# The forward transform's column modes in eight pieces, and half of the input loads issued by ScalarE

## The chip, the cores and the metric

The kernel runs on one core of a Trainium2 chip. The metric is the device time of one execution, in microseconds (us), from the first to the last instruction with the small launch overhead around it. Lower is better.

## What is computed

Two residual convolution layers on an image batch x of shape (8, 32, 512, 512) in float32. Only the start of the first layer matters for this change: its normalization needs the mean and variance of every group of channels, and its convolution needs the lowest 32 by 32 Fourier modes of every image.

```
def _gn(v, G=16, eps=1e-5):
    g = v.reshape(B_, G, C_ // G, H_, W_)
    m = jnp.mean(g, axis=(2, 3, 4), keepdims=True)
    s = jnp.var(g, axis=(2, 3, 4), keepdims=True)
    return ((g - m) / jnp.sqrt(s + eps)).reshape(v.shape)

# layer 0: a convolution in Fourier space that keeps 32 x 32 modes
x_ft = jnp.fft.rfftn(x, axes=(-2, -1))
out_modes = jnp.einsum('bcij,oijc->boij', x_ft[:, :, :m1, :m2], Wc[:, :m1, :m2, :])
x = x + irfftn(out_ft with out_modes in its low corner)      # input: _gn(x)
# layer 1: a 5 x 5 convolution with reflected borders
x = x + _L1_conv_ref(_gn(x), L1_conv_weight)
```

## The kernel before

The program is a row of blocks, and every engine has to be through with a block before any of them starts the next. The first block (called the first stage here) reads all of x once: 268.4 MB (8 x 32 x 512 x 512 x 4 bytes). The change touches this block alone. After it come the mixing of the modes, and then the long part that makes both layers' outputs and reads x again.

In the first stage a sample (one of 8 images with 32 channels) is cut into 16 pairs of channels. A pair is one load of 2 MB into one of four buffers (`x_pair`, `LOADS = 4`). Two engines read each buffer. VectorE runs 8 `bn_stats` on it (statistics for the normalization). TensorE multiplies it by a cosine and sine basis along the image's height (`row_modes`, result `z_ps`), ScalarE copies that to SBUF (`copy_z`), TensorE transposes the previous pair's copy (`transpose`, result `t_ps`), and ScalarE copies the transposed tile to `zt` (`copy_t`). When the 16 pairs of a sample are in `zt`, TensorE multiplies them by the basis along the width (`column_modes`, result `m_ps`, 64 matmuls in the program, which the profile lists as 128 records, since each float32 matmul is two), and ScalarE copies the sample's modes out (`copy_m`).

The order is written by hand in loops: each engine runs a hardware loop of 4 rounds, one round being two samples (32 pairs, `u`). Column modes of the round's first sample (`s = 0`) stand in one block after the row modes and the transposes of pair 17 of the round; those of the second (`s = 1`) stand at the round's end, behind the last pair's transposes. SyncE's queue issues every load: it waits until both readers of a buffer are through (`z_done` from TensorE, `bn_done` from VectorE), and then issues the load of the pair four later. `zt` and `m_ps` have two halves, one for each sample of a round.

Of the kernel before, what the change touches and what calls it, by code (L numbers as in the profile page):

```python
# [27 lines left out]
P = 128  # L28
C = 32
M1 = 32  # L30
M2 = 32
KB = P // C
KI = M1 // KB
# [75 lines left out]
def two_conv_layers(nc, x, coeff_re, coeff_im, proj, weight, dft_h, dft_w, idft_h, idft_w, mats,  # L109
                    ident, out):  # L110
    B, _, H, W = x.shape
    HW = H * W
    HB, WB = H // P, W // P
    Q = H // (2 * STRIPS)
    GPS = C // 2
# [5 lines left out]
    with top:  # L121
        def sem(name):
            return top.enter_context(nc.semaphore(name))
# [29 lines left out]
        with pa:  # L153
            def sb(name, shape, dt=F32):
                return pa.enter_context(nc.sbuf_tensor(name, shape, dt))

            LOADS = 4
            PAIRS = 2 * GPS
            x_pair = sb("x_pair", [P, LOADS, 2, HB * W])
            basis_h = sb("basis_h", [P, HB, 2 * M1])  # L160
            basis_w = sb("basis_w", [P, WB, 2, 2 * M2])
            z = sb("z", [P, 2, W])
            zt = sb("zt", [P, 2, WB, 2 * M1, C])
# [16 lines left out]
            xa = x.rearrange("b (g i) (p j) w -> b g p i (j w)", i=2, j=HB)  # L180
            NCONST = 3 * 16

            with nc.Block() as block:
                @block.sync
                def _(sp):
                    sp.dma_start(basis_h[:], dft_h).then_inc(const_in, 16)
                    sp.dma_start(basis_w[:], dft_w).then_inc(const_in, 16)
                    sp.dma_start(mat[:], mats).then_inc(const_in, 16)
                    for n in range(LOADS):
                        sp.dma_start(x_pair[:, n], xa[0, n]).then_inc(x_in[n], 16)  # L190

# [9 lines left out]
                    if B > 2:  # L201
                        with sp.Fori(0, B // 2 - 1) as i:
                            refill(i, PAIRS)
                    refill(B // 2 - 1, PAIRS - LOADS)

                @block.tensor
                def _(pe):
                    pe.wait_ge(const_in, NCONST)

                    def row_modes(i, u):  # L210
                        pe.wait_ge(x_in[u % LOADS], i * (16 * PAIRS // LOADS) + 16 * (u // LOADS + 1))
                        for j in range(HB):
                            for ch in range(2):
                                last = nc.tensor.matmul(  # L214
                                    z_ps[u % 2][64 * ch:64 * ch + 64], basis_h[:, j],
                                    x_pair[:, u % LOADS, ch, j * W:(j + 1) * W],
                                    start=(j == 0), stop=(j == HB - 1))
                        last.then_inc(z_done, 1)

                    def transpose(i, u):  # L220
                        pe.wait_ge(z_copied, i * PAIRS + u + 1)
                        if u >= 2:
                            pe.wait_ge(t_copied, i * PAIRS + u - 1)
                        for k in range(WB):
                            last = nc.tensor.transpose(t_ps[u % 2][:, k], z[:, u % 2, k * P:(k + 1) * P],
                                                       mat[:, IDENT])
                        last.then_inc(t_done, 1)

                    def column_modes(i, s):

                        pe.wait_ge(t_copied, i * PAIRS + GPS * (s + 1))
                        for ki in range(KI):
                            for n in range(2 * WB):
                                k, ri = n // 2, n % 2
                                m = (ki * 2 + ri) * KB
                                last = nc.tensor.matmul(
                                    m_ps[s][:, ki * 2 * M2:(ki + 1) * 2 * M2],
                                    zt[:, s, k, m:m + KB, :], basis_w[:, k, ri],
                                    start=(n == 0), stop=(n == 2 * WB - 1))
                        last.then_inc(m_done, 1)  # L240
# [12 lines left out]
                def _(act):  # L253
                    def copy_z(i, u):
                        act.wait_ge(z_done, i * PAIRS + u + 1)
                        nc.scalar.copy(z[:, u % 2], z_ps[u % 2][:]).then_inc(z_copied, 1)  # L256

                    def copy_t(i, u):
                        act.wait_ge(t_done, i * PAIRS + u + 1)
                        g = u % GPS  # L260
                        nc.scalar.copy(
                            zt[:, u // GPS, :, :, 2 * g:2 * g + 2].rearrange("p k m c -> p (k m) c"),
                            t_ps[u % 2][:].rearrange("p k (c m) -> p k m c", c=2)).then_inc(t_copied, 1)

                    def copy_m(i, s):
                        act.wait_ge(m_done, i * 2 + s + 1)

                        nc.scalar.copy(modes_x[:, i * 2 + s], m_ps[s][:])
# [12 lines left out]
                def _(dve):  # L281
# [504 lines left out]
        with pc:  # L786
# [8 lines left out]
            PAIRS = Q // 2 + 1  # L795
# [11 lines left out]
            row_modes = sb("row_modes", [P, 2, KB, C, HALF + 1])  # L807
# [753 lines left out]
```

## Time and profile before

| | us |
|---|---|
| median of 3 runs | 4539.13 |
| lowest and highest of them | 4528.98, 4559.7 |
| the profiled execution's own time | 4545.43 |
| its span, first to last instruction | 4543.5 |
| first stage within it (first instruction of the next stage) | 743.65 |

The profiled execution is 6.3 us above the median, within the spread of the runs. The span is 1.9 us shorter than the time of the same execution. The first stage is a sixth of the span. Busy times over the whole span say little about it, so views of the trace that are cut to the first 744 us are what to read.

### The profile page before, as it was taken

What the parts mean: (1) busy time and instruction counts of PE and PEld (TensorE: products, weight loads), DVE (VectorE), ACT (ScalarE), POOL (GpSimd) and SP (SyncE); (2) the same over time, 40 slices, a digit from 0 to 9 for tenths busy, and PEclk for the clock granted to TensorE, in tenths of its full rate; (3) what the DMA queues carried; (4) which work ended last, traced back from release to release, by engine and by line L of the source; (5) the groups of instructions that cost most, each with busy time, mean ns of one, the idle gap of its engine ahead of it and who ended that gap; (6) DMA issues with size and microseconds to landing.
All of it is one profiled execution on the core that took longest, in us unless ns stands there. A gap on an engine that the chain in (4) does not pass through costs nothing.

```text
span 4543.5 us, 155643 instructions
## 1 busy us (share of the span) xinstructions
PE 4236.2 (93%) x60178; PEld 2157.6 (47%) x60178; DVE 4228.5 (93%) x4126; ACT 2128.6 (47%) x3574; POOL 1110.0 (24%) x638
## 2 busy tenths in 40 slices
PE   7999997379999999999999999999999999999999
PEld 3444444234444444444444444444444445444445
DVE  8897886879999999999999999999999999999998
ACT  1222221255555555555555555555555555555554
POOL 0000100022222232222222222322222222323322
PEclk9998996589999999999999999999999999999999
DMA  9898894246666666666666666665666566666665
GB/s 410 361 396 343 365 397 152 74 108 153 155 147 151 156 152 150 148 158 152 150 150 155 155 147 151 154 157 144 155 153 156 146 151 156 152 160 150 156 158 125
DMA packets 372635, 830.41 MB, mean 183 GB/s; under 512 B 70144, under 2 KB 71424, under 8 KB 339328
## 3 DMA queue, kind: packets, MB, share of 16 engines
q1 hardware_dynamic: 372352, 826.53, 64.5%
q8 instruction: 191, 3.13, 0.3%
q14 instruction: 92, 0.75, 0.0%
HBM read 554.66 MB, written 271.58 MB: 182 GB/s over the span
## 4 chain that ended last, share of the span: by engine, by line
DVE 35%; issue 21%; PE 11%; ACT 4%; POOL 3%; SPq 2%; DVEq 1%; ACTq 1%; DMA 1%; POOLq 0%
DVE e_ring L1399 11%; DVE x_ring L1384 10%; PE acc L1090 9%; DVE y L1426 4%; ACT split L1238 4%; DVE y L1434 3%; POOL point L1050 3%; DVE split L1417 2%; PE area L1105 2%; DVE point L1412 1%; DVE point L1404 1%; SPq L949 1%; DVE y L1440 1%; SPq L966 1%; DVE y_src L1344 1%
## 5 line engine op out<-in xcount | busy, mean ns | idle before, releaser
L1090 PE MATMUL acc<-split,taps 64*64 64x512 f16 x43104 | 2579.3, 377 | 52.7 <-DVE y L1426 30.1
L1090 PEld LDWEIGHTS acc<-split,taps 64*64 64x64 f16 x43104 | 1298.5, 106 | 1247.8 <-issue 272.9
L1238 ACT ACTIVATE split<-point,cur 128x1032 f16<-128x1032 f32 (+1 forms) x872 | 985.8, 1136 | 764.7 <-POOL point L1050 742.1
L1417 DVE SCALAR_TENSOR_TENSOR split<-point,cur,split 128x1032 f16<-128x1032 f32 (+1 forms) x872 | 1109.7, 1277 | 108.3 <-ACT split L1238 106.9
L291 DVE BATCH_NORM_STATS2 bn<-x_pair 128x6 f32<-128x512 f32 x1024 | 620.1, 679 | 96.4 <-DMA x_pair<-x 86.1
L1038 POOL TENSOR_TENSOR point<-x_ring 128x1032 f32<-128x1032 f32 (+1 forms) x176 | 412.5, 2344 | 1056.6 <-DVE e_ring L1399 856.5
L1384 DVE SCALAR_TENSOR_TENSOR x_ring<-area,cur,x_ring 128x1024 f32<-128x1024 f32 x520 | 650.0, 1276 | 7.6 <-PE area L1105 5.3
L1399 DVE SCALAR_TENSOR_TENSOR e_ring<-x_ring 128x2064 f32<-128x2064 f32 (+2 forms) x353 | 634.5, 1798 | 0.0
L1105 PE MATMUL area<-cols,staged 64*128 64x512 f32 x2080 | 551.2, 632 | 72.3 <-issue 39.3
L1090 PE MATMUL acc<-split,center 64*64 64x512 f16 x8256 | 592.7, 379 | 0.0
L1038 POOL TENSOR_TENSOR point<-e_ring 128x1032 f32<-128x1032 f32 (+1 forms) x176 | 411.1, 2336 | 734.2 <-DVE split L1417 734.2
L214 PE MATMUL z_ps<-x_pair,basis_h 128*64 128x512 f32 x2048 | 471.9, 604 | 59.8 <-DMA x_pair<-x 56.3
L1264 ACT ACTIVATE y<-acc,cur,unscale 128x1024 f32<-128x1024 f32 (+1 forms) x176 | 212.0, 1205 | 581.5 <-PE acc L1090 581.5
L1050 POOL TENSOR_TENSOR point<-e_ring 128x516 f32<-128x516 f32 x176 | 235.3, 1337 | 925.4 <-DVE split L1417 916.0
L1090 PEld LDWEIGHTS acc<-split,center 64*64 64x64 f16 x8256 | 257.5, 107 | 204.8 <-issue 2.4
L1105 PEld LDWEIGHTS area<-cols,staged 64*128 64x128 f32 x2080 | 184.9, 187 | 300.1 <-issue 300.1
L1245 ACT ACTIVATE triple<-acc,cur,unscale 128x1024 f32<-128x1024 f32 (+1 forms) x176 | 212.0, 1205 | 213.7 <-DVE y L1426 196.1
L256 ACT COPY z<-z_ps 128x512 f32<-128x512 f32 x128 | 75.1, 586 | 501.7 <-PE z_ps L214 501.7
L214 PEld LDWEIGHTS z_ps<-x_pair,basis_h 128*64 128x64 f32 x2048 | 137.3, 138 | 309.7 <-issue 237.2
L1426 DVE SCALAR_TENSOR_TENSOR y<-acc,unscale,triple 128x1024 f32<-128x1024 f32 (+1 forms) x176 | 223.8, 1271 | 5.1 <-issue 2.9
L1440 DVE SCALAR_TENSOR_TENSOR y<-acc,unscale,y 128x1024 f32<-128x1024 f32 x168 | 213.7, 1272 | 15.0 <-PE acc L1090 15.0
L1412 DVE TENSOR_TENSOR point<-e_ring 128x1032 f32<-128x1032 f32 x168 | 222.4, 1324 | 0.0
(144 smaller groups left out, 2340.4 us busy)
## 6 DMA issues: line engine op xcount, KB each, us to landing
x_ring<-x SPq DMA_DIRECT2D x2056, 128.0 KB, 2.6
x_pair<-x SPq DMA_DIRECT2D x128, 2048.0 KB, 14.8
result<-y SPq DMA_DIRECT2D x2048, 128.0 KB, 2.4
coeff_raw<-coeff_re SPq DMA_DIRECT2D x32, 128.0 KB, 2.7
coeff_raw<-coeff_im SPq DMA_DIRECT2D x32, 128.0 KB, 2.9
x_ring<-x SPq DMA_DIRECT2D x48, 64.0 KB, 2.3
modes_store<-modes_y SPq DMA_DIRECT2D x1, 2048.0 KB, 6.3
y_modes<-modes_store SPq DMA_DIRECT2D x8, 256.0 KB, 3.1
```

Source lines behind the costliest of these rows:

```text
L214: last = nc.tensor.matmul(z_ps[u % 2][64 * ch:64 * ch + 64], basis_h[:, j], x_pair[:, u % LOADS, ch, j * W:(j + 1) * W], start=(j == 0), s ...
L291: last = nc.vector.bn_stats(bn[:, s, 2 * g + ch, j], x_pair[:, u % LOADS, ch, j * W:(j + 1) * W])
L1038: nc.gpsimd.tensor_tensor(point_of(ch, k), a, b, ALU.subtract).then_inc(pt_ready[k], 1)
L1050: nc.gpsimd.tensor_tensor(point[:, Q_, 0], one(e_ring, u, 2), one(e_ring, u, 1), ALU.subtract).then_inc(pt_ready[Q_], 1)
L1090: last = nc.tensor.matmul(bank[2 * C * c:2 * C * (c + 1), s], lhs, split[rows, k, g_part, c, a:a + W], start=first and a == 0 and n == 0, ...
L1105: last = nc.tensor.matmul(area[1 if p.c % 3 == 2 else 0][:, j], staged[half, p.c % 3], cols[half], start=True, stop=True)
L1238: nc.scalar.activation(half(ch, k, 0), point_of(ch, k), ACT.Copy, scale=cur[:, ch.par, GAIN:GAIN + 1]).then_inc(hi_ready[k], 1)
L1384: nc.vector.scalar_tensor_tensor(rows, area[1 if p.c % 3 == 2 else 0][:], cur[:, p.par, ALPHA:ALPHA + 1], rows, ALU.mult, ALU.add).then_in ...
L1399: nc.vector.scalar_tensor_tensor(e_ring[:, here], x_ring[:, here], -2.0, x_ring[:, there], ALU.mult, ALU.add).then_inc(e_ready, 2 if also ...
L1412: nc.vector.tensor_tensor(point_of(v, I_), two(e_ring, v, 3), two(e_ring, v, 1), ALU.subtract).then_inc(pt_ready[I_], 1)
L1417: nc.vector.scalar_tensor_tensor(half(ch, k, 1), point_of(ch, k), cur[:, ch.par, GAIN:GAIN + 1], half(ch, k, 0), ALU.mult, ALU.subtract).t ...
L1426: nc.vector.scalar_tensor_tensor(wide(v, y2[:, v.um % 2]).rearrange("p s w -> p (s w)"), wide(v, acc[v.um % 2][:]).rearrange("p s w -> p ( ...
```

## The change

Three things change in the first stage, and nothing outside it.

- `column_modes` of a sample is cut into 8 pieces of 8 matmuls (16 records in the profile), one for each `ki`. The pieces stand behind pairs 1, 3, 5, 7, 9, 11, 13 and 14 of the next sample (`COLUMN_TURNS`). The last sample's 8 pieces stand together behind its last transposes.
- The loops are by sample: sample 0 is written out, then 3 rounds of samples 1 and 2, 3 and 4, 5 and 6, then sample 7 is written out (`in_turn`). VectorE's and GpSimd's loops are as before. A sample's last transposes now stand behind the next sample's first row modes.
- The loads that refill the buffers of odd pairs are issued from ScalarE's queue, behind `copy_t` of the pair before, with the same two waits. SyncE issues those of even pairs, and the first four loads as before.

```diff
+            COLUMN_TURNS = (1, 3, 5, 7, 9, 11, 13, 14)
+            def in_turn(eng, sample):
+                sample(0, 0)
+                if B > 2:
+                    with eng.Fori(0, B // 2 - 1) as i:
+                        sample(i * 2 + 1, 1)
+                        sample(i * 2 + 2, 0)
+                sample(B - 1, 1)
+            def refill(eng, n, g):
+                if isinstance(n, int) and n == B - 1 and g >= GPS - LOADS:
+                    return
+                eng.wait_ge(z_done, n * GPS + g + 1)
+                eng.wait_ge(bn_done, n * GPS + g + 1)
+                v = g + LOADS
+                eng.dma_start(x_pair[:, g % LOADS],
+                              xa[n + v // GPS, v % GPS]).then_inc(x_in[g % LOADS], 16)
...
-                    def refill(i, count):
-                        for u in range(count):
-                            sp.wait_ge(z_done, i * PAIRS + u + 1)
-                            sp.wait_ge(bn_done, i * PAIRS + u + 1)
-                            v = u + LOADS
-                            sp.dma_start(x_pair[:, u % LOADS],
-                                         xa[i * 2 + v // GPS, v % GPS]).then_inc(x_in[u % LOADS], 16)
+                    def sample(n, s):
+                        for g in range(0, GPS, 2):
+                            refill(sp, n, g)
...
-                    with pe.Fori(0, B // 2) as i:
-                        for u in range(PAIRS):
-                            row_modes(i, u)
-                            if u:
-                                transpose(i, u - 1)
-                            if u == GPS + 1:
-                                column_modes(i, 0)
-                        transpose(i, PAIRS - 1)
-                        column_modes(i, 1)
+                    def column_modes(n, s, ki):
+                        if ki == 0:
+                            pe.wait_ge(t_copied, n * GPS + GPS)
+                        for t in range(2 * WB):
...
+                        if ki == KI - 1:
+                            last.then_inc(m_done, 1)
+                    def sample(n, s):
+                        for g in range(GPS):
+                            row_modes(n, g)
+                            if g:
+                                transpose(n, g - 1)
+                            elif not isinstance(n, int) or n > 0:
+                                transpose(n - 1, GPS - 1)
+                            if g in COLUMN_TURNS and (not isinstance(n, int) or n > 0):
+                                column_modes(n - 1, 1 - s, COLUMN_TURNS.index(g))
+                    in_turn(pe, sample)
+                    transpose(B - 1, GPS - 1)
+                    for ki in range(KI):
+                        column_modes(B - 1, 1, ki)
...
-                    with act.Fori(0, B // 2) as i:
-                        for u in range(PAIRS):
-                            copy_z(i, u)
-                            if u:
-                                copy_t(i, u - 1)
-                            if u == GPS + 2:
-                                copy_m(i, 0)
-                        copy_t(i, PAIRS - 1)
-                        copy_m(i, 1)
+                    def sample(n, s):
+                        for g in range(GPS):
+                            copy_z(n, g)
+                            if g:
+                                copy_t(n, s, g - 1)
+                            elif not isinstance(n, int) or n > 0:
+                                copy_t(n - 1, 1 - s, GPS - 1)
+                            if g % 2:
+                                refill(act, n, g)
+                        if not isinstance(n, int) or n > 0:
+                            copy_m(n - 1, 1 - s)
+                    in_turn(act, sample)
+                    copy_t(B - 1, 1, GPS - 1)
+                    copy_m(B - 1, 1)
```

What this does to the order on TensorE. First the middle of a loop round of the kernel before, from the transposes of pair 16 of the round over the row modes of pair 18 to the transposes of pair 17 (`REGISTER_ALU` rows compute a semaphore's target):

```order
L225 MATMUL t_ps<-mat,z 128x128 x4
L236 MATMUL m_ps<-basis_w,zt 128x64 x64
L214 MATMUL z_ps<-x_pair,basis_h 64x512 x8
L221 REGISTER_ALU
L225 MATMUL t_ps<-mat,z 128x128 x4
```

The same engine in the changed kernel, at the head of the loop, pairs 0 to 2 of a sample:

```order
L188 UNCONDITIONAL_BRANCH
L188 ISA
L226 MATMUL z_ps<-x_pair,basis_h 64x512 x8
L233 ISA
L235 REGISTER_ALU
L237 MATMUL t_ps<-mat,z 128x128 x4
L226 MATMUL z_ps<-x_pair,basis_h 64x512 x8
L233 ISA
L235 REGISTER_ALU
L237 MATMUL t_ps<-mat,z 128x128 x4
L248 MATMUL m_ps<-basis_w,zt 128x64 x8
L226 MATMUL z_ps<-x_pair,basis_h 64x512 x8
```

One block of 64 column matmuls is gone from between two pairs, and blocks of 8 stand behind a pair's transposes instead.

On ScalarE the kernel before has two copies for each pair and nothing else:

```order
L256 COPY z<-z_ps 128x512 [waits z_done]
L261 COPY zt<-t_ps 128x256x2 [waits t_done]
L255 REGISTER_ALU
L256 COPY z<-z_ps 128x512 [waits z_done]
L261 COPY zt<-t_ps 128x256x2 [waits t_done]
```

In the changed kernel, inside the loop, pairs 1 to 3 of a sample:

```order
L275 COPY z<-z_ps 128x512 [waits z_done]
L279 COPY zt<-t_ps 128x256x2 [waits t_done]
L200 ISA [waits bn_done,z_done]
L200 DMA x_pair<-x 128x2x2048
L274 REGISTER_ALU
L275 COPY z<-z_ps 128x512 [waits z_done]
L279 COPY zt<-t_ps 128x256x2 [waits t_done]
L274 REGISTER_ALU
L275 COPY z<-z_ps 128x512 [waits z_done]
L279 COPY zt<-t_ps 128x256x2 [waits t_done]
L200 ISA [waits bn_done,z_done]
```

Behind every odd pair's copies there are now two waits, one of them on VectorE, and a load; the next pair's `copy_z` is queued behind them.

## Rows read from the trace of the kernel before

**Rows 1.** Windows (busy time of each engine, granted clock, DMA share, GB/s): both parts

```profile
core 0: us, PE busy (x) PEld busy (x) DVE busy (x) ACT busy (x) POOL busy (x), PEclk, DMA share, GB/s
0.00:743.66 743.66, 679.66 (x3585) 327.17 (x3585) 620.06 (x1024) 160.07 (x268) 50.14 (x109) 0.97 0.88 363
743.66:4543.50 3799.84, 3556.50 (x56594) 1830.48 (x56594) 3608.45 (x3102) 1968.54 (x3306) 1059.89 (x530) 0.97 0.60 147
```

**Rows 2.** DMA view of the first 743 us: GB/s in 40 slices

```profile
GB/s 359 418 422 419 420 420 274 422 419 422 204 422 419 420 421 290 403 422 419 332 38 421 420 421 419 318 380 421 420 363 280 420 421 419 419 276 422 419 91 0
```

**Rows 3.** Timeline of TensorE, pairs 15 to 19, 26 and 27

```profile
86.87 3.65 PE L214 MATMUL z_ps<-x_pair,basis_h 128*64 128x512 f32 x16 [0.63 <-DMA x_pair<-x]
...
91.86 3.65 PE L214 MATMUL z_ps<-x_pair,basis_h 128*64 128x512 f32 x16 [0.75 <-DMA x_pair<-x]
...
100.92 14.40 PE L236 MATMUL m_ps<-basis_w,zt 128*128 128x64 f32 x128
115.25 3.65 PE L214 MATMUL z_ps<-x_pair,basis_h 128*64 128x512 f32 x16
118.84 0.66 PE L225 MATMUL t_ps<-mat,z 128*128 128x128 f32 x4
119.42 3.65 PE L214 MATMUL z_ps<-x_pair,basis_h 128*64 128x512 f32 x16
...
148.63 3.65 PE L214 MATMUL z_ps<-x_pair,basis_h 128*64 128x512 f32 x16
...
153.50 3.65 PE L214 MATMUL z_ps<-x_pair,basis_h 128*64 128x512 f32 x16 [0.63 <-DMA x_pair<-x]
```

**Rows 4.** Timeline, ends of rounds 1 to 4: the column modes there

```profile
173.55 3.65 PE L214 MATMUL z_ps<-x_pair,basis_h 128*64 128x512 f32 x16 [0.76 <-DMA x_pair<-x]
179.25 14.51 PE L236 MATMUL m_ps<-basis_w,zt 128*128 128x64 f32 x128 [0.70 <-ACT zt L261]
195.46 7.09 PE L214 MATMUL z_ps<-x_pair,basis_h 128*64 128x512 f32 x32 [1.71 <-issue]
...
355.38 25.14 PE L236 MATMUL m_ps<-basis_w,zt 128*128 128x64 f32 x128 [0.70 <-ACT zt L261]
...
542.08 14.51 PE L236 MATMUL m_ps<-basis_w,zt 128*128 128x64 f32 x128 [0.70 <-ACT zt L261]
...
711.67 3.65 PE L214 MATMUL z_ps<-x_pair,basis_h 128*64 128x512 f32 x16 [0.73 <-DMA x_pair<-x]
715.25 1.41 PE L225 MATMUL t_ps<-mat,z 128*128 128x128 f32 x8
717.36 25.30 PE L236 MATMUL m_ps<-basis_w,zt 128*128 128x64 f32 x128 [0.69 <-ACT zt L261]
743.65 1.19 PE L442 MATMUL stat_ps<-chan_stats,mat 128*128 128x256 f32 x2 [1.00 <-PEq L183]
```

**Rows 5.** Windows before and in the column modes of round 2

```profile
340.00:350.00 10.00, 8.04 (x40) 2.80 (x38) 9.25 (x16) 2.33 (x4) 0.00 (x0) 1.00 1.01 422
...
360.00:365.00 5.00, 5.00 (x26) 5.00 (x25) 4.86 (x9) 0.00 (x0) 2.31 (x6) 0.50 1.01 418
```

**Rows 6.** Timeline of VectorE and ScalarE round the column modes, and of a load-bound pair

```profile
117.22 4.84 DVE L291 BATCH_NORM_STATS2 bn<-x_pair 128x6 f32<-128x512 f32 x8 [0.61 <-DMA x_pair<-x]
...
173.53 4.85 DVE L291 BATCH_NORM_STATS2 bn<-x_pair 128x6 f32<-128x512 f32 x8 [0.15 <-DMA x_pair<-x]
...
177.25 0.59 ACT L256 COPY z<-z_ps 128x512 f32<-128x512 f32 x1 [3.83 <-PE z_ps L214]
177.83 1.36 ACT L261 COPY zt<-t_ps 128x512 f32<-128x512 f32 x2
...
194.46 1.28 ACT L256 ACT_TABLE_LOAD   x1
```

**Rows 7.** The refill line, L198: durations in ns (min/median/max), time to landing

```profile
L198 SPq DMA_DIRECT2D x_pair<-x x124: 367/373/393, 17.9 to 696.5; - x124
...
DMA to landing us min/median/max: 7.5/14.8/15.7
```

More of the change, by code:

```diff
@@ L190, in _ @@
                         sp.dma_start(x_pair[:, n], xa[0, n]).then_inc(x_in[n], 16)
-                    def refill(i, count):
-                        for u in range(count):
-                            sp.wait_ge(z_done, i * PAIRS + u + 1)
-                            sp.wait_ge(bn_done, i * PAIRS + u + 1)
-                            v = u + LOADS
-                            sp.dma_start(x_pair[:, u % LOADS],
-                                         xa[i * 2 + v // GPS, v % GPS]).then_inc(x_in[u % LOADS], 16)
[L201 to L204, printed above, removed]
+                    def sample(n, s):
+                        for g in range(0, GPS, 2):
+                            refill(sp, n, g)
+                    in_turn(sp, sample)
                 @block.tensor
@@ L208, in _, with row_modes @@
                     pe.wait_ge(const_in, NCONST)
[L210 to L211 removed]
+                    def row_modes(n, g):
+                        pe.wait_ge(x_in[g % LOADS], n * (16 * GPS // LOADS) + 16 * (g // LOADS + 1))
                         for j in range(HB):
@@ L214, in row_modes, with transpose @@
                                 last = nc.tensor.matmul(
-                                    z_ps[u % 2][64 * ch:64 * ch + 64], basis_h[:, j],
-                                    x_pair[:, u % LOADS, ch, j * W:(j + 1) * W],
+                                    z_ps[g % 2][64 * ch:64 * ch + 64], basis_h[:, j],
+                                    x_pair[:, g % LOADS, ch, j * W:(j + 1) * W],
                                     start=(j == 0), stop=(j == HB - 1))
                         last.then_inc(z_done, 1)
[L220 to L223, printed above, removed]
+                    def transpose(n, g):
+                        pe.wait_ge(z_copied, n * GPS + g + 1)
+                        if not isinstance(n, int) or n * GPS + g >= 2:
+                            pe.wait_ge(t_copied, n * GPS + g - 1)
@@ L224, in transpose @@
                         for k in range(WB):
-                            last = nc.tensor.transpose(t_ps[u % 2][:, k], z[:, u % 2, k * P:(k + 1) * P],
+                            last = nc.tensor.transpose(t_ps[g % 2][:, k], z[:, g % 2, k * P:(k + 1) * P],
                                                        mat[:, IDENT])
                         last.then_inc(t_done, 1)
[L229 to L240, printed above, removed]
@@ L242, in _ @@
-                    with pe.Fori(0, B // 2) as i:
-                        for u in range(PAIRS):
-                            row_modes(i, u)
-                            if u:
-                                transpose(i, u - 1)
-                            if u == GPS + 1:
-                                column_modes(i, 0)
-                        transpose(i, PAIRS - 1)
-                        column_modes(i, 1)
+                    def column_modes(n, s, ki):
+                        if ki == 0:
+                            pe.wait_ge(t_copied, n * GPS + GPS)
+                        for t in range(2 * WB):
+                            k, ri = t // 2, t % 2
+                            m = (ki * 2 + ri) * KB
+                            last = nc.tensor.matmul(
+                                m_ps[s][:, ki * 2 * M2:(ki + 1) * 2 * M2],
+                                zt[:, s, k, m:m + KB, :], basis_w[:, k, ri],
+                                start=(t == 0), stop=(t == 2 * WB - 1))
+                        if ki == KI - 1:
+                            last.then_inc(m_done, 1)
@@ L265, in copy_m, with copy_z @@
-                    def copy_m(i, s):
-                        act.wait_ge(m_done, i * 2 + s + 1)
-                        nc.scalar.copy(modes_x[:, i * 2 + s], m_ps[s][:])
-                    with act.Fori(0, B // 2) as i:
-                        for u in range(PAIRS):
-                            copy_z(i, u)
-                            if u:
-                                copy_t(i, u - 1)
-                            if u == GPS + 2:
-                                copy_m(i, 0)
-                        copy_t(i, PAIRS - 1)
-                        copy_m(i, 1)
+                    def copy_z(n, g):
+                        act.wait_ge(z_done, n * GPS + g + 1)
+                        nc.scalar.copy(z[:, g % 2], z_ps[g % 2][:]).then_inc(z_copied, 1)
@@ new lines, in copy_t, with copy_m @@
+                    def copy_t(n, s, g):
+                        act.wait_ge(t_done, n * GPS + g + 1)
+                        nc.scalar.copy(
+                            zt[:, s, :, :, 2 * g:2 * g + 2].rearrange("p k m c -> p (k m) c"),
+                            t_ps[g % 2][:].rearrange("p k (c m) -> p k m c", c=2)).then_inc(t_copied, 1)
+                    def copy_m(n, s):
+                        act.wait_ge(m_done, n + 1)
+                        nc.scalar.copy(modes_x[:, n], m_ps[s][:])
```

8 lines of the change are left out of this document (removed).

## The prediction

> **What bounds the kernel now.** I cut the trace to the part that changes. The windows give a first stage of 743.66 us out of 4543.5, with 363 GB/s over it [rows 1]. The DMA view of the stage in 40 slices says what that mean hides: nearly all slices stand at 418 to 422 GB/s, and about ten fall to between 38 and 403 [rows 2]. So two things alternate. Where the slices are at 420, the loads set the pace; where they dip, something keeps the buffers from coming free.
>
> TensorE's timeline tells both apart [rows 3]. In the load-bound stretch a pair starts every 4.99 us (86.87, 91.86), and each row-modes group waits 0.63 to 0.76 us on its load. Over a longer stretch, from the first pair at about 11.4 us to pair 16 at 91.86, it is 80.5 / 16 = 5.03 us a pair. I use 5.02. At 100.92 the column modes start and hold TensorE for 14.33 us, until 115.25. From there eight pairs go by without a wait on a load, 115.25 to 148.63: (148.63 - 115.25) / 8 = 4.17 us a pair, TensorE's own pace. This is catching up at 0.85 us a pair after the block. The four buffers do not cover 14.3 us: VectorE starves too and starts a pair at 117.22 after a wait [rows 6]. The loads stop and the dip in the slices follows.
>
> The other column block, at each round's end, is worse: 14.51 us at 179.25, then 1.71 us before the next row modes, and in rounds 2 and 4 it takes 25.14 and 25.30 us [rows 4]. The granted clock explains the long ones: 1.00 in the row modes before, at 8.04 us busy in 10, and 0.50 inside the column block with TensorE busy all the time [rows 5]. That is 2.4 and 1.2 GHz. The four round ends split two and two; the four blocks in mid-round took 14.3 to 14.5 us each, as the one shown.
>
> **TensorE's new pace.** No matmul is added or removed, so I sum work by the rows. A piece is an eighth of the block: 14.33 / 8 = 1.79 us. Eight of a sample's pairs cost 4.17 us, eight cost 4.17 + 1.79 = 5.96 us, and a sample 16 x 4.17 + 14.33 = 81.1 us [rows 3]. The loads need 16 x 5.02 = 80.3 us a sample. These are within 1% of each other, TensorE just above. VectorE needs 16 x 4.84 = 77.4 us [rows 6] and ScalarE 16 x 1.2. So in samples 1 to 7 TensorE sets the pace and the loads nearly do.
>
> **The sum.** Sample 0 has no pieces and stays load-bound: the first pair of sample 1 starts at 91.9 us as now. Its second waits once more on a load, 0.85 us. Seven samples take 7 x 81.1 = 567.7. Loop heads: TensorE sat 1.71 us at a back edge [rows 4]; there will be two back edges and an entry. The entry falls where TensorE has slack, so I add 2 x 1.6 = 3.2. That gives 91.9 + 0.9 + 567.7 + 3.2 = 663.7 for the end of the last pair's turn. Behind it, now: last row modes at 711.67, column block at 717.36, thus 5.69 us, less the pair's own 4.17 = 1.5 us, which remains. Then the last sample's eight pieces, which nothing covers: 14.5 us at full clock or 25.3 at half. Both were seen at this place, in equal number, and nothing in the change decides between them, so I size this term at the middle, 19.9, and keep both ends. The block ends at 663.7 + 1.5 + 19.9 = 685.1. It ends now at 717.36 + 25.30 = 742.7. The gain is 57.6 us before the next part.
>
> As a cross-check from the loads: alone they would allow the last pair to start at 11.4 + 127 x 5.02 = 649 us, against 663.7 - 4.2 = 659.5 by TensorE. Even a perfect hiding could not win more than another 10 us.
>
> **The loads from ScalarE.** What it removes from SyncE's queue is free: SyncE has nothing else in this stage. On ScalarE it adds an issue for each odd pair. No row shows ScalarE issuing; SyncE's takes 0.37 us [rows 7], and the other end I take is a copy's length, 1.36 / 2 = 0.7 [rows 6]. ScalarE idles 3.83 us before a copy, which covers both ends, so I take nothing for the issue itself; without that cover 62 issues would cost 23 to 43 us. The second cost is lateness. SyncE could issue as soon as both readers were through. ScalarE first has `copy_z`, the wait for the transposes and `copy_t`: 0.59 + 0.59 and a tenth or so, 1.3 us after the row modes. In the load-bound part VectorE is through 4.85 us after the landing and TensorE 3.6, so that 1.3 us lie beside VectorE's rest. In the TensorE-bound part they delay an odd buffer by 1.3 us. A buffer has 4 x 5.07 = 20.3 us a turn, of which 3.6 are TensorE's, and a load took 14.8 us to land with three in flight [rows 7]: 1.9 us are left, 0.6 for odd ones. That is thin, and the pieces make turns uneven by 1.8 us. I put the loss at 3 us in sum, bounded by none and by 0.23 us a pair over 112 pairs, 26 us (0.23 us is an eighth of the 1.8 us by which turns differ; rival 1 below). The third is the new wait: behind ScalarE's wait on VectorE stands the next `copy_z`, and TensorE's transposes wait for that. It would bite only if VectorE were more than a pair behind TensorE; at 4.84 against 5.07 us it is not, so I take nothing.
>
> From the trace, then: the slices stand at 420 GB/s whenever the single queue is full [rows 2], with three loads in flight; a second queue finds no idle share to use, and I count no gain. The Trainium skill, "DMA: Bandwidth & Descriptors", section "Issuing engines are not separate DMA queues", states the same for any issuing engine, and its section on queues, rings and completion order says that each DMA engine takes turns between the queues packet by packet. By that rule a later load on ScalarE's queue takes half the rate from an earlier one on SyncE's, and early in sample 0, where pair 3 (SyncE) and 5 (ScalarE) are both in flight, pair 3 would land up to a pair's time later; no run here shows it yet. It moves when a load lands, not how many bytes move in sum, and sample 0 has slack to recover it.
>
> ScalarE also loads its table at each loop head, 1.28 us [rows 6]: beside TensorE's first row modes of the sample, 3.65 us, so nothing.
>
> **Total.** 4545.4 - 57.6 + 3 = 4490.8, and I predict 4491 us. Against the profiled execution that is -1.2%. Against the median of 4539.1, which is 6.3 us lower, -1.06%: the runs differ by steps about as long as a half-clock block costs (10.8 us), so the changed kernel, with one such block exposed in place of four, should not keep all of that difference.
>
> **Rivals.**
> 1. Thin buffers. Loads late from ScalarE, landing in the wrong order through two queues, and uneven turns cost TensorE a wait in each sample. At 5.3 instead of 5.07 us a pair this is 112 x 0.23 = 26 us: 4514 us. For it: three resources within 5% of each other, and 0.6 us of slack on odd buffers. Against it: loads run ahead when nothing stops them, with 7.5 us to landing at the fastest [rows 7].
> 2. The clock. Pieces keep the clock up, because row modes at 1.00 surround each; and the last block stays at full: 4491 - 5.4 = 4486 us. The reverse, half clock at the end, 4496 us. I keep these inside the forecast's own range.
> 3. Slower than before. Two queues bring down the rate at which the 16 DMA engines move the loads. Its place is every pair of samples 0 to 7. The stage would end at 11.4 + 127 x 2.097 MB / rate + 5.7 + 25.3: at 380 GB/s 743 us, no gain; that is the point from which it decides. At 350 GB/s 803 us, 61 us later: 4606. Nothing in the trace speaks for it, and a load's contiguous runs stay 8 KB (4 rows of 512 floats) on either queue; but one queue is all that it shows.
> 4. The change doesn't do what it says: pieces are in place, but TensorE waits on something else in each, `zt` or `m_ps`. Then the stage stays near 743 us. The order on TensorE shows the first piece behind pair 1, a whole row-modes group after the transposes that it needs, so `zt`'s copy (0.6 us) lies beside 3.6 us of row modes. Time 4530 to 4545.
>
> **How the numbers follow.** Forecast with either clock at the end, 4480 to 4500 us: 0.65. Rival 1, 4500 to 4525: 0.22. Rival 4 and other small mishaps: 0.08. Rival 3: 0.05. The range 4474 to 4520 holds the first case and most of the second; its low end is the full-clock value with no lateness, 4482, less what the median stood below the profiled execution. A measurement of this kernel can tell about 1%, and 1% below the median is 4493.7 us, inside the forecast's own range. Faster by over 1%: about four fifths of the first case, 0.53. Within 1%: the rest of it, rival 1 and 4, 0.41. Slower by over 1%: rival 3 and what I did not think of, 0.06.
>
> **What would show it.** In the profile after: the stage at about 688 us; slices at 405 to 420 GB/s with no dips but at the end; no column group of 14 us except the last; pairs with a piece 5.96 us apart from the next, those without 4.17, and hardly a wait of TensorE on a load after sample 1. Waits of over 0.5 us on loads in most samples would show rival 1. GB/s below 400 where TensorE waits on loads would show rival 3. A fall of the granted clock inside a sample would make me wrong by half of its length.

## The result, and the profile after

The changed kernel takes 4485.57 us, the median of 4 runs (4484.51 to 4488.67), against 4537.51 us for the kernel before in the same comparison (4528.98 to 4559.7). The ratio is 0.9889, with a 95% interval of 0.9865 to 0.9912: 52 us or 1.1% less. The prediction was 4491 us, with a range of 4474 to 4520.

In the profiled executions the time goes from 4545.43 to 4488.67 us, 56.8 us less, and two windows say where. The columns are as in [rows 1]: the first stage, up to the first instruction of the next, and the rest.

```profile
0.00:685.10 685.10, 653.29 (x3585) 309.00 (x3585) 615.22 (x1024) 157.28 (x265) 50.40 (x109) 0.99 0.96 394
685.10:4486.90 3801.80, 3561.72 (x56594) 1830.93 (x56594) 3608.79 (x3102) 1968.85 (x3306) 1058.16 (x530) 0.97 0.61 147
```

The stage is 58.6 us shorter (743.66 to 685.10), the rest 2.0 us longer (3799.84 to 3801.80), which is nothing: over all kernels here that rest, the same code, took 3797 to 3805 us. TensorE works 26 us less in the stage although the same matmuls run: some 21 us of it are the two column blocks that ran at half clock before (25.14 and 25.30 us against 14.51), and the loads' mean goes from 363 to 394 GB/s. The DMA view of the first 685 us shows the dips of [rows 2] gone, but for small ones:

```profile
GB/s 351 421 404 415 420 420 419 419 420 420 420 418 420 419 420 382 394 420 420 418 404 420 419 420 409 381 394 420 421 399 419 418 421 419 407 420 420 421 99 1
```

TensorE's timeline answers to [rows 3] and [rows 4]. The rows at L226 are the starts of pairs 0, 1, 2, 4, 5 and 6 of sample 1, of pair 2 of sample 2, and of pair 0 of samples 3 and 5, the two loop heads. One piece is shown (104.51), and the last sample's eight pieces, which stand together (669.67).

```profile
95.46 3.65 PE L226 MATMUL z_ps<-x_pair,basis_h 128*64 128x512 f32 x16 [0.75 <-DMA x_pair<-x]
...
100.44 3.65 PE L226 MATMUL z_ps<-x_pair,basis_h 128*64 128x512 f32 x16 [0.74 <-DMA x_pair<-x]
...
104.51 1.90 PE L248 MATMUL m_ps<-basis_w,zt 128*128 128x64 f32 x16
106.34 3.65 PE L226 MATMUL z_ps<-x_pair,basis_h 128*64 128x512 f32 x16
...
116.62 3.65 PE L226 MATMUL z_ps<-x_pair,basis_h 128*64 128x512 f32 x16
120.20 0.66 PE L237 MATMUL t_ps<-mat,z 128*128 128x128 f32 x4
120.79 3.65 PE L226 MATMUL z_ps<-x_pair,basis_h 128*64 128x512 f32 x16
...
126.69 3.65 PE L226 MATMUL z_ps<-x_pair,basis_h 128*64 128x512 f32 x16
...
187.16 3.65 PE L226 MATMUL z_ps<-x_pair,basis_h 128*64 128x512 f32 x16
...
260.44 5.16 PE L226 MATMUL z_ps<-x_pair,basis_h 128*64 128x512 f32 x16 [2.58 <-issue]
...
425.77 3.65 PE L226 MATMUL z_ps<-x_pair,basis_h 128*64 128x512 f32 x16 [2.52 <-issue]
...
669.67 14.51 PE L248 MATMUL m_ps<-basis_w,zt 128*128 128x64 f32 x128 [0.93 <-ACT zt L279]
```

A turn (from one pair's start to the next) without a piece is 4.17 us (116.62 to 120.79), one with a piece 5.90 (120.79 to 126.69), and a sample 80.8 (106.34 to 187.16). The wait at 100.44 is the last on a load that the trace shows for TensorE in this stage. The waits of the stage, summed, say the same (who waited for whom, us in total, times, longest):

```profile
DVE bn L315 <- DMA x_pair<-x: 45.6, 49, 12.1
PE z_ps L226 <- DMA x_pair<-x: 24.6, 11, 12.1
```

Before, TensorE waited 56.3 us on loads, 60 times. Of the 24.6 us now, 12.1 are the wait for the first load.

### The profile page after: what moved, and what is told of

It is laid out like the page before. It is cut to its first block, busy times and chain, and to the rows that moved or that the text cites. A ratio compares the mean times of both kernels' runs of the same rounds, so it can differ in the third digit from the quotient of the medians.

```text
span 4486.9 us, 155518 instructions
## 1 busy us (share of the span) xinstructions
PE 4215.0 (94%) x60178; PEld 2139.9 (48%) x60178; DVE 4224.0 (94%) x4126; ACT 2126.1 (47%) x3571; POOL 1108.6 (25%) x638
## 4 chain that ended last, share of the span: by engine, by line
DVE 29%; issue 21%; PE 12%; SPq 7%; POOL 5%; ACT 3%; DMA 2%; DVEq 1%; ACTq 1%; POOLq 0%
PE acc L1114 10%; DVE e_ring L1423 10%; DVE x_ring L1408 8%; SPq L973 4%; DVE y L1458 4%; DVE y L1450 3%; ACT split L1262 3%; POOL point L1074 3%; SPq L990 2%; DMA x_ring<-x 2%; PE area L1129 2%; POOL point L1062 2%; DVE split L1441 1%; DVE y_src L1368 1%; DVE point L1428 1%
## 5 line engine op out<-in xcount | busy, mean ns | idle before, releaser
L226 PE MATMUL z_ps<-x_pair,basis_h 128*64 128x512 f32 x2048 | 474.2, 605 | 29.9 <-DMA x_pair<-x 24.6
L226 PEld LDWEIGHTS z_ps<-x_pair,basis_h 128*64 128x64 f32 x2048 | 138.2, 138 | 270.5 <-issue 250.6
```

Source lines behind the costliest of these rows:

```text
L226: last = nc.tensor.matmul(z_ps[g % 2][64 * ch:64 * ch + 64], basis_h[:, j], x_pair[:, g % LOADS, ch, j * W:(j + 1) * W], start=(j == 0), s ...
```

## The experiments

Twelve kernels ran. Each was timed against the kernel before, whose median moved between 4530.5 and 4538.4 us from one comparison to the next, so small differences are read from the traces. The table has the seven kernels that differ only in the pieces and in who issues the refills, and the changed kernel: medians, and the first stage of the profiled execution. A last block of 14.5 us is one at full clock, one of 25 to 26 us one at half clock.

| kernel | pieces per block, who issues refills | us (range, runs) | ratio (95%) | stage, profiled | last block in it |
|---|---|---|---|---|---|
| changed | 1, split | 4485.6 (4484.5 to 4488.7, 4) | 0.9889 (0.9865 to 0.9912) | 685.1 | 14.5 |
| e1 | 1, SyncE | 4486.6 (4484.0 to 4494.8, 6) | 0.9891 (0.9871 to 0.9911) | 682.4 | 14.5 |
| e4 | 1, ScalarE | 4481.7 (4480.4 to 4483.9, 5) | 0.9879 (0.9858 to 0.9901) | 681.2 | 14.5 |
| e6 | 4, SyncE | 4493.2 (4487.1 to 4496.6, 4) | 0.9902 (0.9876 to 0.9928) | 695.1 | 25.3 |
| e9 | 4, ScalarE | 4487.8 (4485.5 to 4490.3, 5) | 0.9897 (0.9876 to 0.9917) | 686.8 | 14.5 |
| e7 | 4, split | 4518.3 (4506.2 to 4529.1, 10) | 0.9958 (0.9942 to 0.9973) | 717.8 | 26.0 |
| e2 | 8, SyncE | 4526.9 (4521.5 to 4538.5, 12) | 0.9979 (0.9964 to 0.9995) | 731.6 | 25.5 |
| e3 | 8, split | 4545.6 (4540.2 to 4555.8, 12) | 1.0024 (1.0011 to 1.0037) | 742.9 | 14.5 |

### One part alone, or blocks in place of pieces

The spreading alone (e1):

```diff
-                        for g in range(0, GPS, 2):
+                        for g in range(GPS):
                             refill(sp, n, g)
...
-                            if g % 2:
-                                refill(act, n, g)
```

> The changed kernel with every load issued by SyncE again: the spreading alone. Theory (the spreading is the whole gain; ScalarE's issue costs a little): pair 3 no longer lands behind pair 5, the first pair of sample 1 starts near 92 us where the changed kernel has 95.5, TensorE sets the pace from there, stage about 682 us, time 4480 to 4486 us, 0 to 5 us under the changed kernel's 4485.6. Rival (the split of the issue gives part of the gain, by issuing loads earlier or side by side): 4492 or more. Rival (split and single queue are alike): 4485 to 4487 with the first pair of sample 1 at 95 us still.

Measured: 4486.6 us, the same as the changed kernel, and 0.6 us over the theory's range. The stage is 2.7 us shorter, and the place is the start. With the split (first fence) TensorE waits for pair 4 until 37.26; with one queue (second fence) it starts that pair at 31.54.

```profile
27.30 3.65 PE L226 MATMUL z_ps<-x_pair,basis_h 128*64 128x512 f32 x16 [0.55 <-DMA x_pair<-x]
...
37.26 5.82 PE L226 MATMUL z_ps<-x_pair,basis_h 128*64 128x512 f32 x16 [5.72 <-DMA x_pair<-x]
```

```profile
26.55 3.65 PE L226 MATMUL z_ps<-x_pair,basis_h 128*64 128x512 f32 x16 [0.75 <-DMA x_pair<-x]
31.54 3.65 PE L226 MATMUL z_ps<-x_pair,basis_h 128*64 128x512 f32 x16 [0.74 <-DMA x_pair<-x]
```

The rows at 27.30 and 26.55 are pair 3, those at 37.26 and 31.54 pair 4. In the changed kernel pair 5, ScalarE's first load, was issued at 22.68 and took 14.1 us to land, thus at 36.7; pair 4, SyncE's, was issued at 18.58 and took 18.6 us, thus landed at 37.2, behind the load that is needed after it. The prediction had this order for pair 3; it was pair 4. Of the 5.7 us between 37.26 and 31.54, 3.5 are left at pair 0 of sample 1 (95.46 against 92.01). The theory's stage was right (682); its 3 us cannot be seen in the time.

The eight pieces in one block behind pair 1, one queue (e2; the edit of e1, and this):

```diff
-            COLUMN_TURNS = (1, 3, 5, 7, 9, 11, 13, 14)
+            COLUMN_TURNS = (1,) * 8
...
-                            if g in COLUMN_TURNS and (not isinstance(n, int) or n > 0):
-                                column_modes(n - 1, 1 - s, COLUMN_TURNS.index(g))
+                            for ki in range(KI):
+                                if COLUMN_TURNS[ki] == g and (not isinstance(n, int) or n > 0):
+                                    column_modes(n - 1, 1 - s, ki)
```

> The changed kernel's loops, with SyncE issuing every load and the eight pieces in one block behind pair 1 of the next sample: only the loops differ from the kernel before, and the second block of a round now stands in mid-stream too. Theory (a block of 14.3 us overruns four buffers and costs the loads 6.4 us more than its share, from 91.86 to 173.55 us in the trace of before: 15 pairs in 81.7 us against 75.3): 91.9 + 7 x 86.7 + 1.5 + 14.5 = 715 us for the stage at full clock, time 4514 to 4522 us. It should show few or no blocks at half clock, since those stood at round ends only. Rival (the loops and the place of the round-end block are what gave the gain, not the size of the pieces): 4490 or less. Rival (blocks fall to half clock wherever they stand): 4530 or more, with 25 us blocks in its trace.

Measured: 4526.9 us, 5 us over the theory's range. The first two blocks start at 100.75 and 187.64, 86.9 us a sample, as worked out (86.7); the two loop heads, 2.3 us each, had been left out. So of the 52 us, about 11 come with the loops (the round-end blocks have moved into the stream, where all seven ran at full clock) and 40 with cutting the block. The 12 times lie in two groups: nine from 4521.5 to 4528.8 and three from 4537.7 to 4538.5. The profiled one, 4538.2, has the last block at half clock:

```profile
699.27 3.65 PE L226 MATMUL z_ps<-x_pair,basis_h 128*64 128x512 f32 x16 [0.72 <-DMA x_pair<-x]
702.85 1.41 PE L237 MATMUL t_ps<-mat,z 128*128 128x128 f32 x8
705.19 25.52 PE L248 MATMUL m_ps<-basis_w,zt 128*128 128x64 f32 x128 [0.93 <-ACT zt L280]
```

The same block with the split of the refills between SyncE and ScalarE (e3; the edit of e2 without that of e1):

> As the block kernel beside it, but with odd pairs' loads issued by ScalarE: the second part of the change on top of blocks. ScalarE now sits in the wait for row modes behind a 14 us block while odd buffers are free. Theory (ScalarE's queue gives nothing and its lateness costs some us a sample, since VectorE frees a buffer during the block and ScalarE cannot issue before the row modes behind it): 5 to 25 us over the block kernel with one queue. Rival (no difference): within 3 us of it.

Measured: 4545.6 us, 19 us over one queue and 0.2% slower than the kernel before. By the starts of the last block (727.45 against 705.19) the split costs 22 us. The theory was right in size. Its reason, ScalarE stuck behind the block, is tested below with shorter blocks; all refills from ScalarE beside the 14 us block were not run.

All refills from ScalarE, eight pieces (e4):

> The changed kernel with every refill issued by ScalarE, so one queue carries them in order, all 1.3 us later than SyncE could. Theory (lateness is hidden, and only the mixing of two queues at the start costs 3 us): 4481 to 4487 us, first pair of sample 1 near 92 us. Rival (thin buffers: 1.3 us on each turn of 20.3 us costs TensorE waits): 4495 us or more, with waits of TensorE on loads in each sample. Rival (ScalarE's wait on VectorE holds up the next copy and so the transposes): TensorE waits on ScalarE's copies, 4500 or more.

Measured: 4481.7 us. The first pair of sample 1 starts at 91.92, no longer behind, and the stage is 681.2 us. Being late by ScalarE's copies is hidden when there is one queue. In the profiled executions e4 is 6.8 us shorter than e1 (4480.4 against 4487.2); only 1.2 of them lie in the stage, the rest in the code that no kernel changes.

### Is TensorE the pace?

Half of every piece left out (e5), which leaves out half of the sum over the image's width in the column modes:

```diff
-                        for t in range(2 * WB):
+                        for t in range(WB):
...
-                                start=(t == 0), stop=(t == 2 * WB - 1))
+                                start=(t == 0), stop=(t == WB - 1))
```

> The changed kernel with each column piece cut to its first half of the width (4 of its 8 matmuls), so half of the column modes' sum is left out. Theory (TensorE paces samples 1 to 7 with 81.1 us against the loads' 80.3): the loads take over at once, and of the 7.2 us a sample only 0.8 to 1 come back, the 2.5 us at the two loop heads hide too, and the uncovered last block halves: 7 + 5 + 7 = 16 to 22 us less, 4464 to 4470 us, with TensorE waiting on loads in most pairs. Rival (TensorE alone is the bound, the loads have room): 7 x 7.2 + 7.2 = 57 us less, 4428 us.

Measured: 4470.2 us (4468.9 to 4472.1, 4 runs), ratio 0.9857 (0.9833 to 0.9881), 15 us less than the changed kernel. The halved last block took 11.4 us and not the 7.2 of full clock; without that it would be some 19 us less (an estimate). The window from 100 to 650 us in the changed kernel (first fence) and here (second) shows the bound pass from TensorE to the loads: busy 544.3 of 550 us against 509.8, and 414 against 416 GB/s. The first number behind the window's length is TensorE's busy time, the last one the rate of the loads. VectorE (the third busy time) is at 533 of 550 us in the second, so it has little room either.

```profile
100.00:650.00 550.00, 544.31 (x3016) 259.11 (x3018) 520.49 (x867) 130.58 (x221) 40.59 (x85) 1.00 1.01 414
```

```profile
100.00:650.00 550.00, 509.76 (x2650) 215.37 (x2648) 533.01 (x882) 132.94 (x226) 39.80 (x84) 1.00 1.00 416
```

### How much the buffers hold, with one queue and with two

Two blocks of 7.2 us, `COLUMN_TURNS = (1, 1, 1, 1, 9, 9, 9, 9)`, one queue (e6):

> All loads from SyncE, and the column modes in two blocks of 7.2 us, behind pairs 1 and 9. Theory (the loads keep on through the first ten us or so of a block, as in the window of the column block before, 410 GB/s; a block under that costs the loads nothing): 4484 to 4492 us. Rival (the buffers have 1.9 us of slack, as the prediction put it, and anything over it stops the loads): a cost between that of eight pieces and of one block, 4500 to 4515 us.

Measured: 4493.2 us, 1 us over the theory's range, in two groups (4487.1, 4489.8 and 4496.55, 4496.56); the profiled one has the last block at half clock, 25.3 us. From 100 to 650 us TensorE does not wait on one load. So a 7.2 us block with SyncE's queue costs little: the last block starts at 668.85 here and at 666.93 in e1, 2 us later.

The same blocks with the split (e7):

> As the kernel with two blocks, but with the changed kernel's split of the loads between SyncE and ScalarE. Theory (a block bunches the landings of the two queues, the pair in SyncE's queue waits for its share while ScalarE's is early; with one block this cost 19 us, with eight pieces none that can be told): 5 to 15 us over the one-queue kernel with two blocks. Rival (it needs the whole 14 us block): within 3 us of it.

Measured: 4518.3 us, 25 us more, over both ranges (22 us by the starts of the last block, 690.84 against 668.85). From 100 to 650 us the loads of e6 (first fence) and e7 (second: q1 is SyncE's, the other ScalarE's):

```profile
DMA packets 29234, 225.67 MB, mean 410 GB/s; under 512 B 1717, under 2 KB 1717, under 8 KB 1717
...
x_pair<-x SPq DMA_DIRECT2D x107, 2048.0 KB, 12.0
```

```profile
DMA packets 28081, 216.77 MB, mean 394 GB/s; under 512 B 1648, under 2 KB 1648, under 8 KB 1648
...
x_pair<-x SPq DMA_DIRECT2D x52, 2048.0 KB, 14.0
x_pair<-x ACTq DMA_DIRECT2D x52, 2048.0 KB, 13.2
```

A load takes 14.0 and 13.2 us to land instead of 12.0, although fewer bytes move. TensorE waits 15 times on loads in this window. Two causes were open: the sharing, and ScalarE's lateness. So the same blocks with every refill from ScalarE (e9):

> Two blocks of 7.2 us again, now with every refill issued by ScalarE: one queue, but late like ScalarE's loads in the split. It parts the two things that the split does. With two blocks, one queue of SyncE took 4493 us, the split 4518. Theory S (two queues share the DMA engines, so the load needed next gets half the rate while a later one takes the rest; one queue keeps the order): 4486 to 4497 us, no waits of TensorE on loads after sample 0. Theory L (being late by ScalarE's two copies costs it): 4512 us or more, with such waits, since now every pair is late and not only the odd ones.

Measured: 4487.8 us, in the range of Theory S and 30 us under the split, and no wait of TensorE on a load of over 0.6 us in that window. One queue that is as late as ScalarE's does not cost what the split costs, though it is not free: it is 6 us above the same queue with pieces (e4). So it is the second queue and not the lateness by itself.

More lateness, for the odd pairs of the changed kernel only (e8):

```diff
                             copy_z(n, g)
+                            if g % 2 == 0 and g:
+                                refill(act, n, g - 1)
+                            elif g == 0 and (not isinstance(n, int) or n > 0):
+                                refill(act, n - 1, GPS - 1)
...
-                            if g % 2:
-                                refill(act, n, g)
```

> The changed kernel with ScalarE issuing each odd pair's load only behind the copy of the next pair's row modes, so 3 to 5 us later than in the changed kernel. Theory A (thin buffers, from the prediction: 16.7 us from a free buffer to its next use for an odd pair, 14.8 of them for the load; 4 us more cannot be hidden): 30 us or more over the changed kernel, 4515 or more. Theory B (a load is faster when fewer are in flight, 12.3 us in the median of the changed kernel and 7.5 at the fastest, so lateness is taken back): 0 to 15 us over it.

Measured: 4596.6 us (4586.2 to 4615.7, 4 runs), ratio 1.0127 (1.0099 to 1.0155): 111 us over the changed kernel, as Theory A had it. Not all of this is waiting. The profiled execution (4615.7 us) has a stage of 816.1 us, 131 more than the changed kernel's: 76 us are TensorE's waits on loads (100.4 against 24.6), 41 us are row modes that ran slower (515.1 us busy against 474.2, at a mean granted clock of 0.93 from 100 to 650 us against 1.00), and 12 are a last block at half clock. And then the same lateness for every load, in one queue (e12):

```diff
                             copy_z(n, g)
+                            if g:
+                                refill(act, n, g - 1)
+                            elif not isinstance(n, int) or n > 0:
+                                refill(act, n - 1, GPS - 1)
```

> Eight pieces, every refill from ScalarE, and each one only behind the copy of the next pair, so 3 to 5 us later than ScalarE's loads in the changed kernel, in one queue. With the split, the same lateness of the odd pairs alone took the time to 4597. Theory R (a buffer's round is too short: 3.6 us of row modes, about 5 us of lateness and the load's 14.8 us at the full rate make 23.4 us against a round of four pairs, 20.3): 3.1 / 4 = 0.8 us a pair, some 90 us more than the 4482 of the kernel with every refill from ScalarE, 4560 to 4600, with DMA well below 420 GB/s. Theory S (the sharing of two queues was the cause there, and one queue in order takes lateness back): 4480 to 4500.

Measured: 4484.6 us (4482.3 to 4485.7, 4 runs), ratio 0.9887 (0.9856 to 0.9917), in the range of Theory S, and the last block starts at 669.18. ScalarE issues 4.4 or 6.1 us behind the row modes here, and 0.8 us behind them in e4. Theory A's reason falls with this: 3.6 to 5.3 us of lateness on every load cost 3 us in all in one queue (4484.6 against 4481.7). The sum that it used was wrong in taking 14.8 us for a load whatever the load waits behind; here the median is 10.3 us. A load lands 4.9 us before its use in e4 (the median from sample 2 on) and 1.0 us before it in e12, so the lateness used up slack that was there. In the late split kernel the timeline and the issues from 388 to 389 us show what two queues do: SyncE and ScalarE issue at the same instant, and the loads take 12.9 and 13.4 us to land.

```profile
388.54 33.72 SPq L200 DMA_DIRECT2D x_pair<-x  x4
388.62 0.42 ACTq L200 DMA_DIRECT2D x_pair<-x  x1
...
400.17 0.38 ACTq L200 DMA_DIRECT2D x_pair<-x  x1
402.04 19.08 DVE L317 BATCH_NORM_STATS2 bn<-x_pair 128x6 f32<-128x512 f32 x32 [0.37 <-DMA x_pair<-x]
402.06 3.65 PE L226 MATMUL z_ps<-x_pair,basis_h 128*64 128x512 f32 x16 [1.55 <-DMA x_pair<-x]
```

```profile
x_pair<-x SPq DMA_DIRECT2D x1, 2048.0 KB, 12.9
x_pair<-x ACTq DMA_DIRECT2D x1, 2048.0 KB, 13.4
```

Both readers start at 402 us on ScalarE's load, 13.4 us old. SyncE's load, which is needed only at 407.97, landed 0.6 us before it. The rate then falls to 180 GB/s in the window from 400 to 402 us, and to 90 from 412 to 414. So the two loads share the rate, end together, and leave nothing behind them in either queue. Over 100 to 650 us the landings say the same of all kernels: with one queue no two loads land less than 4.8 us apart (e1, e2, e4, e6, e9 to e12 and the kernel before), in e8 40 of 89 neighbours land within 1 us, and in e7 28 of 102 within 4.5 us. In the changed kernel it is 12 of 108, and loads still land 4.1 us before their use in the median, so TensorE does not wait there. The mean rate in this window is 345 GB/s in e8, and 411 in e12.

### Loops written out

Eight pieces with SyncE's queue (e10) and with ScalarE's (e11):

```diff
-                sample(0, 0)
-                if B > 2:
-                    with eng.Fori(0, B // 2 - 1) as i:
-                        sample(i * 2 + 1, 1)
-                        sample(i * 2 + 2, 0)
-                sample(B - 1, 1)
+                for n in range(B):
+                    sample(n, n % 2)
```

> Eight pieces, all loads from SyncE, and the loops of SyncE, TensorE and ScalarE written out for all eight samples. Theory (TensorE is the pace, so its 2.5 us of idle at each of two loop heads is on the path): 5 us less in the stage, 677 us, and 4479 to 4483 us in all. Rival (written-out code has to be fetched and costs as much in gaps of its own): 4485 or more.

> The same with every refill from ScalarE, which had the lowest time so far (4481.7 us with loops). Theory: 5 us less than that, 4475 to 4479 us, the best version of these. Rival (its 4 us over the kernel with SyncE's queue were chance of the runs): the same as the written-out kernel with SyncE's queue, within 3 us.

Measured: 4475.8 us (three runs at 4474.8 to 4475.8, two at 4487.3 and 4488.1), ratio 0.9876 (0.9853 to 0.9898), with SyncE's queue, and 4476.1 us (three at 4475.4 to 4476.1, two at 4485.9 and 4486.9), ratio 0.9882 (0.9859 to 0.9905), with ScalarE's. Both beat the kernel before and, by their lower groups, the changed kernel by 10 us; the theory of e10 had 4479 to 4483. The last block of e10 starts at 659.76 where e1 starts it at 666.93: 7.2 us, more than the 5 us of idle, since at one loop head the row modes also ran 5.35 us at a lowered clock in place of 3.65. Written out, the two queues are alike, so the lower time of e4 was not ScalarE's queue. The profiled execution with SyncE's queue is one of the upper group, and its last block again has the half clock:

```profile
659.76 25.63 PE L244 MATMUL m_ps<-basis_w,zt 128*128 128x64 f32 x128 [0.93 <-ACT zt L275]
```

## Why the prediction was right, and where not

**TensorE's new pace: right.** The prediction had 4.17 and 5.96 us a turn and 81.1 us a sample; measured are 4.17, 5.90 and 80.8. TensorE is busy for 544 of 550 us, and with half of its column work left out 15 us came back: it set the pace. That it was 15 and not 57 us shows the loads close behind, as the prediction had them.

**Start of sample 1: predicted 3.6 us too early.** 91.9 predicted, 95.46 measured. The first load is used at 12.12 instead of 11.4, and the rest is the wrong order of two loads, which the prediction named but took to be wholly recovered.

**Loop heads: mis-sized.** 3.2 us were predicted for two. Measured are 2.58 and 2.52 us of idle, and 1.5 us for slow row modes behind the first, 6.6 in sum. The row before [rows 4] was that of a head which a column block preceded.

**Last block: inside its bounds.** 19.9 us was the middle of 14.5 and 25.3; the traced execution has 14.5, and by their times the other three have it too, as all four lie within 4.2 us. The misses cancel: 3.6 and 3.4 us too little, 5.4 us too much here and 2 us too much for the seven samples (7 x 80.8 against 7 x 81.1). The last block ends at 684.2 (predicted 685.1, and 688 with lateness). That the time came within 6 us of the forecast is in part this luck.

**ScalarE's issue: right at nothing.** It took 0.38 us, inside the bounds. The issue comes 0.8 us behind the row modes and not 1.3, as the queue issues while `copy_t` still runs:

```profile
390.74 0.59 ACT L275 COPY z<-z_ps 128x512 f32<-128x512 f32 x1 [2.99 <-PE z_ps L226]
391.32 0.61 ACT L279 COPY zt<-t_ps 128x512 f32<-128x512 f32 x1
391.50 0.39 ACTq L200 DMA_DIRECT2D x_pair<-x  x1
```

**Thin buffers: the step that failed.** "a load took 14.8 us to land with three in flight [rows 7]: 1.9 us are left, 0.6 for odd ones." 14.8 us was a load's time in a full queue, not what a load needs. With one queue, 3.6 to 5.3 us of extra lateness on every load cost 3 us in all (e12), and blocks of 7.2 us cost 2 (e6). What was left was 4.9 us a load in e4, read from landing to use. The 3 us that it put into the sum were of the right size by luck: what the split costs in the changed kernel is 2.7 us, at the start, from another cause. What rival 1 describes exists, but it needs two queues together with a block of 7 us or with late loads.

**Two queues and the rate.** Rival 3 did not come: most slices of the changed kernel's stage stand at 418 to 421 GB/s, with loads in both queues. The Trainium skill, "DMA: Bandwidth & Descriptors", section "Queues, rings and completion order", has each DMA engine alternate between queues. The traces agree: pair 4 landed behind pair 5 in the changed kernel, and two loads that were issued together at 388.6 us in e8 landed 0.6 us apart, where one queue has them 4.8 us apart or more. The runs add a price: 19 to 25 us with blocks (e3 over e2, e7 over e6), and 112 us when late (e8 over e12), about a third of it through TensorE's lower clock.

**Against the median.** I argued that the changed kernel should not keep the 6.3 us between the profiled execution and the median, because half-clock blocks make the steps. This held: the profiled gain is 56.8 us, that of the medians 52. The kernel before has four blocks at the end of a round or of the stage, where half clock was seen, the changed kernel one, and its runs spread 4 us instead of 31. The changed kernel did keep 3.1 us of it: its profiled execution is the longest of its four.

What stays open is why the clock falls in some last blocks and not in others. It fell in none of the mid-stream blocks and pieces traced. The place is always a block behind a wait of 0.7 to 0.9 us on ScalarE's copy, but full-clock blocks have that too.

## What to carry to other kernels

Cut work that is due once per sample into pieces that fit the buffers' slack, and size the gain by which engine is next: here the loads came within 1% of TensorE, so half of the column work would have given only 15 us more, and writing the loops out gave 10. Keep loads that are consumed in order in one queue: splitting them saved nothing here while the issuing engine had time, and it took slack that was missed as soon as anything was late. The latency of a load in a full queue says nothing about slack; read the time from landing to use, or delay the issue and look.

## What the hardware showed that I had not expected

A column block of 128 matmul records takes 14.5 or 25.1 to 26.4 us by the granted clock, at the end of a round or of the stage. The times of one kernel fall in groups about 11 us apart: near 4526 and 4538 (e2), 4475.6 and 4487.7 (e10). The traces fit this: those of e2, e6 and e10 are from the upper group and have the half clock in the last block, that of e11 is from the lower group (4475.4) and has the full one. No kernel was traced in both groups. A median of few runs can sit in either, so a difference of 10 us between two such kernels means nothing until the last block's clock is looked at.
